# The q/k norms of a fused transformer: VectorE and ScalarE, or VectorE and GpSimd tile by tile

## What was changed

The clamp is made per tile of tokens (16 sums per row) right after that tile's q and k are rotated. GpSimd raises the clamped sums to the power -0.5 itself, and scales the rows of tile t after its additions of tile t+1, so that additions and scalings alternate. ScalarE's Ln and Exp of the norms are gone, and gelu's table is loaded after the third v tile.

```diff
+        pool.memset(inv_root[:, :, :], -0.5)
...
+        def unit(n, m):
+            if m % 2 == 0:
+                pool.wait_ge(nrm_ready, NQ * n + m // 2 + 1)
+                nc.gpsimd.tensor_tensor(rn[:, m // 2, :, :], nrm[:, m // 2, :, :], inv_root[:, :, :], ALU.pow).then_inc(rn_ready, 1)
+                pool.wait_ge(rn_ready, NQ * n + m // 2 + 1)
+            pool.wait_ge(added, 8 * n + m + 1)
+            t = heads(qk[m // 2][m % 2])
+            nc.gpsimd.tensor_tensor(t, t, rn[:, m // 2, m % 2, :].unsqueeze(2).broadcast_to([P, HEADS, DH]), ALU.mult).then_inc(normed, 1)
...
                 nc.gpsimd.tensor_tensor(t, t, rs[m % 2][:, :], ALU.add).then_inc(added, 1)
-            pool.wait_ge(rn_ready, n + 1)
-            for m in range(2 * NQ):
-                pool.wait_ge(added, 8 * n + m + 1)
-                t = qk[m // 2][m % 2]
-                nc.gpsimd.tensor_tensor(heads(t), heads(t), rn[:, m // 2, m % 2, :].unsqueeze(2).broadcast_to([P, HEADS, DH]), ALU.mult).then_inc(normed, 1)
+                if m in (3, 5, 7):
+                    unit(n, m - 3)
+                    unit(n, m - 2)
+            unit(n, 2 * NQ - 2)
+            unit(n, 2 * NQ - 1)
...
-            act.wait_ge(nrm_ready, 2 * n + 1)
-            S(nrm[:, :, :, :], nrm[:, :, :, :], ACT.Ln).then_inc(nrm_ready, 1)
-            act.wait_ge(nrm_ready, 2 * n + 2)
-            wait(act, normed, 8 * n)
-            S(rn[:, :, :, :], nrm[:, :, :, :], ACT.Exp, scale=-0.5).then_inc(rn_ready, 1)
-
+                if t == 2 and ffn is not None:
+                    nc.scalar.preload_act_table_set("gelu_and_others")
...
-        def norms(n):
-            dve.wait_ge(ss_ready, 8 * n + 8)
-            V.tensor_scalar(nrm[:, :, :, :], ss[:, :, :, :], W_SCALE * W_SCALE * 1e-24, None, ALU.max).then_inc(nrm_ready, 1)
+        def norms(n, t):
+            dve.wait_ge(ss_ready, 8 * n + 2 * t + 2)
+            wait(dve, rn_ready, NQ * (n - 1) + t + 1)
+            V.tensor_scalar(nrm[:, t, :, :], ss[:, t, :, :], W_SCALE * W_SCALE * 1e-24, None, ALU.max).then_inc(nrm_ready, 1)
...
             for m in range(2 * NQ):
                 rotate(n, m)
+                if m % 2:
+                    norms(n, m // 2)
...
-            norms(n)
```

More of the change, by code:

```diff
@@ L1186, in transformer @@
     sq = [sb(f"sq{q}", [P, INNER]) for q in range(2)]
-    ss = sb("ss", [P, NQ, 2, HEADS]); nrm = sb("nrm", [P, NQ, 2, HEADS]); rn = sb("rn", [P, NQ, 2, HEADS])
+    ss = sb("ss", [P, NQ, 2, HEADS]); nrm = sb("nrm", [P, NQ, 2, HEADS]); inv_root = sb("inv_root", [P, 2, HEADS]); rn = sb("rn", [P, NQ, 2, HEADS])
     vv = [sb(f"vv{t}", [P, INNER]) for t in range(NQ)]
```

## What the kernel has to compute

```python
def l2norm(t):
    return t / jnp.clip(jnp.linalg.norm(t, axis=-1, keepdims=True), 1e-12)
...
h = shift_token(x)
qkv = h @ wqkv
q, k, v = jnp.split(qkv, 3, axis=-1)
q, k, v = (to_heads(q), to_heads(k), to_heads(v))
q = l2norm(q) * qs
k = l2norm(k) * ksc
q, k = rotary_xpos(q, k)
o = local_attention(q, k, v)
...
h = h @ w1 + b1
a, g = jnp.split(h, 2, axis=-1)
h = a * jax.nn.gelu(g, approximate=False)
x = x + h @ w2 + b2
```

## The kernel as it stood

| | |
|---|---|
| time, median of 3 runs | 2491.23 us (2486.6 to 2492.78) |
| the profiled execution: own time, span | 2496.69 us, 2494.8 us |
| TensorE matmul busy | 2172.8 us (87%) |
| VectorE busy | 1805.4 us (72%) |
| ScalarE busy | 1035.1 us (41%) |
| GpSimd busy | 678.4 us (27%) |
| chain that ended last, by engine | PE 25%, DVE 20%, ACT 3%, issue 3% |

### Its profile

The page is one execution under the profiler, slowest core; times in us unless marked ns, Lnnn a source line. Parts: engine busy times, 40 slices in busy tenths (PEclk is TensorE's granted clock), DMA queues, the critical chain, the costliest instruction groups (busy, mean ns, idle before and its releaser), DMA issues.

```text
span 2494.8 us, 56196 instructions
## 1 busy us (share of the span) xinstructions
PE 2172.8 (87%) x22158; PEld 1448.1 (58%) x22158; DVE 1805.4 (72%) x5457; ACT 1035.1 (41%) x3115; POOL 678.4 (27%) x528
## 2 busy tenths in 40 slices
PE   6888888866999997697588899988999999999997
PEld 5777777754888886464244444444445444444543
DVE  5555555556777774697688888878777887887885
ACT  2333333321223321254345544544455554455552
POOL 0000000005223320551643444235322344323330
PEclk9999999997999998798699999999999999999999
DMA  3000000003322312330100000000000000000000
GB/s 143 12 12 12 12 12 9 12 10 78 114 82 86 115 45 57 117 112 24 68 14 14 9 12 1 13 12 1 1 5 1 14 18 14 9 18 18 14 18 17
DMA packets 64036, 84.36 MB, mean 34 GB/s; under 512 B 14564, under 2 KB 52024, under 8 KB 63784
## 3 DMA queue, kind: packets, MB, share of 16 engines
q1 hardware_dynamic: 57256, 63.65, 8.1%
q0 software_dynamic: 6528, 17.25, 2.6%
HBM read 59.38 MB, written 21.50 MB: 32 GB/s over the span
## 4 chain that ended last, share of the span: by engine, by line
PE 25%; DVE 20%; ACT 3%; issue 3%; POOL 0%; DMA 0%; DVEq 0%; SPq 0%; ACTq 0%; POOLq 0%
PE bank L1476 4%; PE bank L1492 4%; PE bank L1550 4%; PE bank L1449 3%; DVE qk_rows L1743 2%; PE bank L1526 2%; DVE ss L1748 2%; DVE pr L1776 2%; PE bank L1539 2%; PE bank L1519 1%; DVE pr L1789 1%; DVE pr L1788 1%; PE bank L1517 1%; DVE xn_raw L1815 1%; DVE rs L1746 1%
## 5 line engine op out<-in xcount | busy, mean ns | idle before, releaser
L1392 POOL TENSOR_TENSOR qk_rows<-qk_rows,rs 128x512 f32<-128x512 f32 x128 | 162.5, 1269 | 726.8 <-DVE rs L1747 726.8
L675 ACT ACTIVATE gelu<-p_h,b 128x360 f32<-128x360 f32 x192 | 107.6, 561 | 275.2 <-PE p_h L616 274.4
L1776 DVE CUSTOM_DVE_ANT_0 pr<-bank,mask 128x128 f32<-128x128 f32 (+1 forms) x512 | 158.6, 349 | 56.0 <-PE bank L1519 54.7
L746 POOL DMA_INDIRECT rin<-h_rows,tok x72 | 115.2, 1600 | 223.4 <-PE p_t L602 176.8
L1476 PE MATMUL bank<-xn_hi,w1f_hi 128*128 128x512 f16 (+1 forms) x352 | 136.7, 388 | 37.7 <-ACT on L1649 32.2
L230 ACT ACTIVATE t_f<-p_f 128x32 f32<-128x32 f32 x256 | 50.4, 197 | 267.5 <-PE p_f L158 267.5
L505 POOL TENSOR_TENSOR in_sub<-in_sub,slot_consts 128x1152 f16<-128x1152 f16 (+1 forms) x2 | 8.1, 4060 | 561.2 <-DVE in_sub L497 561.1
L1449 PE MATMUL bank<-wqkv_hi,hs_hi 128*128 128x512 f16 x384 | 146.5, 382 | 12.8 <-DVE wqkv_lo L1270 12.8
L630 PE MATMUL p_y<-w_hi,hid_hi 128*120 128x256 f16 x576 | 157.0, 273 | 0.0
L630 PE MATMUL p_y<-w_hi,hid_lo 128*120 128x256 f16 x576 | 157.0, 273 | 0.0
L630 PE MATMUL p_y<-w_lo,hid_hi 128*120 128x256 f16 x576 | 156.9, 272 | 0.0
(11 more groups left out here) (309 smaller groups left out, 6934.8 us busy)
## 6 DMA issues: line engine op xcount, KB each, us to landing
w_raw<-in_L_ffn_W SPq DMA_DIRECT2D x16, 1024.0 KB, 9.3
expert_rows<-yout SPq DMA_DIRECT2D x24, 360.0 KB, 3.0
xt<-in_xT_tb SPq DMA_DIRECT2D x4, 1024.0 KB, 9.8
h_rows<-rows SPq DMA_DIRECT2D x32, 128.0 KB, 1.7
xr<-in_x_rows SPq DMA_DIRECT2D x8, 512.0 KB, 5.9
x_kept<-x SPq DMA_DIRECT2D x16, 256.0 KB, 2.9
x_chunk<-x_kept SPq DMA_DIRECT2D x16, 256.0 KB, 2.7
out_features<-x SPq DMA_DIRECT2D x16, 256.0 KB, 2.2
```

Of the source, the lines that this page charges most:

```text
L675: nc.scalar.activation(gelu[u % 3][:, :], p_h[u % 3][:, :], ACT.Gelu, bias=b1[c // CPE][:, j:j + 1], scale=1.0 / E_SCALE).then_inc(gelu_re ...
L746: nc.gpsimd.indirect_dma_start(rin[u % 3][:, n, :], None, h_rows, bass.IndirectOffsetOnAxis(tok[:, col:col + 1], 0), bounds_check=T - 1, o ...
L1392: nc.gpsimd.tensor_tensor(t, t, rs[m % 2][:, :], ALU.add).then_inc(added, 1)
L1776: last = V.tensor_tensor_reduce(out=pr[g][b % 3][:, i:j], in0=bank[S_BANKS[g]][:, i:j], in1=mask[:, i:j], scale=-1.0, scalar=3e38, op0=ALU ...
```

## Expected

VectorE was taken to bound a round: -3.43 + 3.1 + 1.2 - 0.3 = +0.6 us, +9 us over 15 rounds; less 4 us in the first round and 2 us on TensorE, net +3 us: 2494 us, range 2464 to 2512 us.

## Timing with the edit

Run time went up by 1.0%.

The kernel became slower: 2512.95 us at the median against 2488.91 us for the kernel before (four executions of each), ratio 1.0105 with a 95% interval of 1.0077 to 1.0132.

The account below looks back on a forecast made before the run.

Parts of the forecast that it names:

- GpSimd's power: GpSimd's power of 16 elements a tile: no measured row; up to 0.5 us a tile taken as hidden before the transposes.
- The first round: First round, which has no gelus: its transposes come earlier, a gain of some 4 us.
- The wait for ScalarE: VectorE's wait for ScalarE's Ln, Exp, table load and first gelu: 2.66 us a round leaves VectorE's chain.
- the single clamp: VectorE's one clamp of 64 elements after the rotations: its 0.77 us a round leaves VectorE's chain.
- four small clamps: VectorE's clamps per tile, each held off by a GpSimd addition: 4 x 0.77 = 3.1 us added a round.
- The layer norm's steps: VectorE's layer norm scaling, cast and subtraction, now beside GpSimd's scalings: an estimated 1.2 us more a round.
- the sum for all but the power: Whole kernel, with the power counted as hidden: net +3 us, giving 2494 us.
- the fifteen rounds behind it: Rounds after the first: +0.6 us each, +9 us in all; TensorE's earlier third-chunk start may return 2 us.

## Afterwards

### Why the prediction was wrong

The prediction said 2494 us, no change worth the name, in a range of 2464 to 2512 us. Measured were 2512.95 us against 2488.91 us before.

**The main cause is GpSimd's power.** The prediction had no row for it and put it at nothing, with the words that up to 0.5 us a tile it is hidden, since the transposes come later than the scalings. That step failed in both parts. Raising 16 elements a row to -0.5 takes 3.06 us in the mean, 12.2 us a round. And as it stands between the additions and the scalings, the last scaling of a round ended 37.5 us after VectorE's first rotation of that round instead of 31.7 us, so that TensorE's last transposes had to wait for it. With the power replaced by a multiplication of the same shape, and all else kept, the kernel took 2493.47 us: the power costs some 20 us net (19.5 us by the medians, 28.0 us between the profiled executions). With twice the elements in each power it took 2684.73 us, which shows most of the cost going by elements and, from there, in full.

**How the power reaches the time.** In a late round, which took 78.0 us instead of 75.3 us, TensorE stood 2.48 and 0.52 us for the last scalings. These waits alone do not make the loss: its idle time in the round was 5.1 us against 4.7 us in the kernel before, which waited for a gelu instead. Behind the waits its granted clock fell from 1 to 0.5, from 2.4 to 1.2 GHz, for 3.4 us while it was busy all along; at half speed that is some 1.7 us, an estimate. The fall is in six of the last seven rounds, in one of them in the kernel before and in none of them with the multiplication. The late round without the fall still took 77.6 us; there GpSimd's work behind its scalings came late enough to run beside VectorE's scalings of the attention weights, and held them (one took 1.27 us instead of 0.35 us). Over the whole span these scalings took 200.8 us against 175.1 us in the kernel before and 174.8 us with the multiplication. All three effects come and go with the power; no run sets them apart.

**The first round.** The prediction gave it a gain of 4 us from earlier transposes. It lost 9.2 us. No gelu stands between the transposes there, and they waited 10.2 us for the scalings behind the powers instead of 6.6 us, and 3.9 us more for a rotation; with the cheap multiplication the waits for the scalings fell to 2.4 us, and the round gained 1.5 us (1281.07 against 1282.62 us at the first layer norm's square).

**The wait for ScalarE went away as said.** The prediction took 2.66 us of waiting for the gelu off each round, and 0.77 us of the single clamp. VectorE's 2.66 us before its first gate (the feed-forward step behind each gelu) are gone, in the changed kernel and in both runs with a cheap multiplication.

**The clamps took what was said on VectorE, and less of the time.** The prediction read in the kernel before that a clamp of 64 elements took 0.77 us in all rounds because GpSimd's addition held VectorE off, and priced four small clamps at 3.1 us a round. In the run with the multiplication they take 0.82 us in the mean for a quarter of the elements, and the first ends 0.03 us after the addition beside it. Four of 0.82 us are 3.3 us a round. Leaving them out brought the kernel from 2493.47 to 2460.34 us, or 2.1 us for each of 16 rounds, in part because GpSimd then held the layer norm's subtraction instead (1.90 us in the mean against 1.23 us). In the changed kernel itself they took 0.62 us in the mean, 2.5 us a round, as some of them ran beside a power. The Trainium skill, page "SBUF — State Buffer", section "SBUF: two separate sides", says that GpSimd and some of VectorE's instructions share a port pair as an exclusive lock, and that the one that comes second fully blocks. Beside additions and scalings the traces agree, clamp and cast alike.

**The layer norm's steps** were priced at 1.2 us a round. In the run with the multiplication the cast rose from 0.69 to 1.37 us and each of the two scalings from 1.06 to 1.13 us in the mean, the subtraction not at all: 0.8 us. In the changed kernel itself they cost nothing, and the two scalings even fell to 0.77 us: the power runs beside them, and it does not hold VectorE.

So the sum for all but the power was close: the cheap multiplication gave 2493.47 us, 2.1 us over the kernel before beside it, where 3 us was predicted, with the first gate 0.4 us later in the round than before, where 0.6 us was predicted. That the whole came so close is in part luck, for the terms were not all right: in the profiled executions the first round gained 1.5 us and not 4, and the fifteen rounds behind it gained 2.9 us (1169.4 against 1172.3 us) where 7 us of loss were predicted. What the run without the power taught beyond the prediction is that taking ScalarE out of the norms pays only as far as the clamps do not give it back: 31 us (2491.38 to 2460.34 us) without any clamps, nothing with four.

**Why 174 us of powers cost only some 20 us.** The power is 2.72 us longer than the multiplication, 174 us over 64 tiles. GpSimd had time to spare before it became the chain, and its powers free VectorE, whose gates' subtraction is 1.07 us in the mean with the power and 1.35 us without. Eight rounds in the middle lost nothing (644.8 before, 643.2 us after). In one of them, read closely, the preparation of the next layer's weights came after the gates instead of beside them, which fits this but is not shown to be the reason. The next 159 us, in the run with 32 elements, cost 171.8 us by the medians and 159.3 us between the profiled executions.

Not tried: the inverse root tile by tile on VectorE or on ScalarE, and gelu's earlier table load by itself.

### What to carry to other kernels

Before an operation moves to an engine, get a duration for that operation on that engine: 16 elements of a power took longer on GpSimd than 512 of a multiplication, and a limit below which it "is hidden" is no estimate. A small VectorE instruction beside a GpSimd addition or scaling costs what is left of GpSimd's instruction, not its own size (0.75 us for a clamp that took 0.17 us beside a power), so one clamp of 64 elements is cheaper than four of 16. Work that ends later also moves what stands behind it: look at what it will then run beside, and at TensorE's granted clock behind each new wait, not only at the wait. Here an engine with slack took the first 174 us of added work for some 20 us and the next 159 us in full; so test at double the cost as well as at none.

### What was not expected of the hardware

GpSimd's power does not hold VectorE off, although it reads and writes SBUF. In the changed kernel 45 of the gates' subtractions ran with only a power beside them, each in 0.69 us, as they do with GpSimd idle. And this cast of the layer norm ran its shortest time in the midst of a power (1706.45 to 1709.38):

```profile
1706.44 1.44 DVE L1822 SCALAR_TENSOR_TENSOR xn_raw<-on,lgb 128x512 f32<-128x512 f32 x2
1707.92 0.69 DVE L1824 CAST xn_hi<-xn_raw 128x1024 f16<-128x1024 f32 x1
```

Beside the scalings of the run with the multiplication the same two took 2.23 and 1.42 us. The Trainium skill, page "SBUF — State Buffer", section "SBUF: two separate sides", says that whoever starts first has the port pair for its whole instruction. The additions and scalings bear that out, and the power does not.

The cost of a power is 2.49 us for 16 more elements on top of 3.06 us for the first 16. If a straight line joins these two sizes, it is 0.16 us an element of a row and some 0.6 us besides, an estimate.

The granted clock of TensorE over the first 600 us reads 0.52 in the changed kernel and 0.97 in the kernel before. The recurrence's products there are 174 ns at the median in both, and the transformer's first v copy even starts 1.3 us earlier (1203.0 against 1204.3 us); nothing of the 24 us lies there. Whole executions say the same: the kernel before took 2488.41 us in an execution with a mean granted clock of 0.854 and 2496.15 us in one with 0.969. The fall behind the waits of the late rounds is another matter, as the matmuls there do start further apart.
